# WKV stage of a decoder layer: exp(u) as a factor in fused operations, its products moved to VectorE, the second norm scaled on ScalarE

## The chip, the cores and the metric

One Trainium2 chip, 8 cores, each with one row of the batch (256 tokens of 512 channels). The metric is the device time of the slowest core in microseconds (us).

## What is computed

Three blocks, each followed by a residual sum and a layer norm over the 512 channels:

```python
x = layernorm(x + attention(x))          # 16 heads, decayed scores, RMS norm, gate, Wo
x = layernorm(x + wkv(k=x, v=ctx))       # the stage that is changed
x = layernorm(x + bitlinear_ffn(x))      # 512 -> 2048 -> 512, ternary weights
```

The middle one is a recurrence over the tokens, for each channel, with w = exp(-exp(time_decay)) and u = time_first. Without the running maximum of the reference, which only keeps numbers in range, it is

```python
aa[t+1] = w * aa[t] + exp(k[t]) * v[t]
bb[t+1] = w * bb[t] + exp(k[t])
y[t] = (aa[t] + exp(u + k[t]) * v[t]) / (bb[t] + exp(u + k[t]))
```

The third block begins with a second normalisation of its input (variance plus an epsilon), so the second layer norm needs two scales: one for the rows that are kept (x2) and one for the normed rows (xn) that feed the matmuls.

## The kernel before

Every core does all of one batch row. Attention runs over 8 pairs of heads; its matmuls are in fp32 split into a high and a low part (w_hi, w_lo, x_hi, x_lo), and TensorE is busy nearly throughout. Each engine has its own queue, an order written out by hand; semaphores with counts tie the queues together. Tokens lie in two tiles t = 0 and 1 of 128; the 512 channels in four groups c of 128. In the WKV stage the channels lie on the partitions (tile x1 is transposed by `turn`, L441, into the PSUM bank pj), and a unit (t, half) is two channel groups of one token tile, 128 x 256 numbers. For each unit:

- ScalarE (L782) makes two sets of exponentials from pj: ek1 = exp(k + min(-u, 0)) and ek2 = exp(k + min(u, 0)), two instructions each. So u is put in as a bias, and both sets are scaled alike.
- GpSimd (L1263) makes the products t1 = ek1 * ctx and t2 = ek2 * ctx.
- VectorE scans ek1 into bb (`key_states`) and t1 into aa (`value_states`), both L1045, one scan for each channel group; adds den = bb + ek2 (L1055) and num = aa + t2 (L1063).
- ScalarE makes rec = exp(-ln(den)) (`inverse`, L788 and L790).
- VectorE does one Newton step on the quotient: den = den * rec (`miss`, L1069), num = (den - 2) * num (`corrected`, L1075), num = num * rec (`negated_quotient`, L1080).
- TensorE transposes num back and adds it to x1 in PSUM bank sc (`x1_again` L528, `add_wkv` L533).

Then VectorE takes the statistics of sc (`x2_stats`, L1017 to L1089), GpSimd the reciprocal roots (L1237), VectorE writes xn (`x2_normed`, L1093) and later x2 (`x2_rows`, L1102) from PSUM, TensorE turns xn (`turn_normed`), and ScalarE and VectorE split it into xq_hi (L794) and xq_lo (L1097, `split_normed`). The feed-forward block is 8 steps s, four for each token tile: `fc(s)` (L570, 32 matmuls), gelu and square on ScalarE (L820, L824), `split_h(s)` on VectorE (hq_hi L1108, hq_lo L1110), `proj(s)` on TensorE (L589, L596), and a sum of squares on GpSimd (L1296).

While the last pair of heads ends, tile 0 is already in the WKV stage: `root_mean_square` (L1014), `x1_rows` (L1026), `x1_stats` and `x1_norm` (L1035) make x1 of a tile, and `mask_last`, `mix_last`, `gate_last` (L862), `split_u_last` (L869) and `last_output` belong to tile 1 of the last pair. TensorE's order around the change is in L504 to L551 and L607 to L618, VectorE's in L1155 to L1217, ScalarE's in L797 to L826, GpSimd's in L1265 to L1328. Two fillers keep TensorE at work: `column_sums` (L474), whose first three matmuls stand ahead of the first transpose, and `keep_warm` (L437), eight matmuls ahead of turn_normed(0) and three behind it. The x1 of tile 1 is turned ahead of add_wkv(0).

## Time and profile before

| | |
|---|---|
| runs | 209.03, 209.03, 208.18 us; median 209.03 |
| the profiled execution, its slowest core (6) | span 205.7 us, from the first to the last instruction |
| spans of the eight cores | 202.6 to 205.7 us |
| TensorE matmul, busy | 188.2 us (91%) |
| VectorE, busy | 151.6 us (74%) |
| ScalarE, busy | 125.2 us (61%) |
| GpSimd, busy | 38.2 us (19%) |
| mean granted clock of TensorE, core 6 | 0.986 |

The profile is of one execution on its slowest core. Its whole time isn't recorded apart from its span; the median of the runs is 3.3 us above the span. Times are from the start of the span. PE is TensorE, DVE VectorE, ACT ScalarE, POOL GpSimd; L and a number is a line of the kernel before. Two operations that follow one another on VectorE overlap by about 0.09 us, so what one adds to a queue is the distance from start to start.

### The profile page before, as it was taken

How to read it: one execution, taken by the hardware profiler on the slowest of the kernel's cores; microseconds unless marked ns; L12 is line 12 of the kernel's file. 1: busy time of each engine (PE TensorE's matmuls, PEld its weight loads, DVE VectorE, ACT ScalarE, POOL GpSimd, SP SyncE). 2: the span in 40 equal slices, each digit the busy share in tenths (PEclk: the TensorE clock that was granted, in tenths of full speed). 3: DMA queues.
4: the chain of work that ended last, by engine and by line, in shares of the span. 5: the costliest groups of instructions: out<-in, count | busy, mean ns of one | idle time of the engine just before them, and what ended most of it. 6: DMA issues, size and time to landing. Idle time of an engine off the chain costs nothing.

```text
span 205.7 us, 3882 instructions; the slowest of 8 cores (202.6 to 205.7 us)
## 1 busy us (share of the span) xinstructions
PE 188.2 (91%) x1515; PEld 167.2 (81%) x1515; DVE 151.6 (74%) x234; ACT 125.2 (61%) x204; POOL 38.2 (19%) x51
## 2 busy tenths in 40 slices
PE   7599999999999997999999999999977789999950
PEld 7499998999999897999889999999844377676620
DVE  0695967735837996897635998775689898967883
ACT  3997546738996945985899883653653483334200
POOL 5000000020020021002002002001453614544541
PEclk9879999999999999999999999999999999999997
DMA  5999999999649109986993800000000000000011
GB/s 118 290 315 331 357 331 348 325 315 315 233 153 292 69 0 277 280 356 186 320 356 131 347 0 0 2 3 0 0 3 0 0 0 3 0 3 0 6 51 51
DMA packets 7938, 31.73 MB, mean 154 GB/s; under 512 B 1008, under 2 KB 1008, under 8 KB 6896
## 3 DMA queue, kind: packets, MB, share of 16 engines
q1 hardware_dynamic: 7776, 30.96, 45.6%
q10 hardware_dynamic: 144, 0.52, 0.9%
q8 instruction: 12, 0.20, 0.4%
q14 instruction: 6, 0.05, 0.1%
HBM read 30.95 MB, written 0.52 MB: 153 GB/s over the span
## 4 chain that ended last, share of the span: by engine, by line
PE 53%; DVE 17%; DMA 13%; issue 7%; ACT 5%; POOL 2%; SPq 1%; POOLq 0%; DVEq 0%; ACTq 0%
PE pj L356 29%; DMA raw<-w_pairs 13%; PE y L596 4%; ACT tern L713 3%; DVE bb L1045 2%; PE y L414 2%; PE y L415 2%; PE y L416 2%; PE sc L365 2%; DVE wo_lo L881 2%; PE pj L570 2%; DVE hq_lo L1110 2%; PE ot L387 2%; DVE aa L1045 2%; DVE hq_hi L1108 2%
## 5 line engine op out<-in xcount | busy, mean ns | idle before, releaser
L356 PE MATMUL pj<-x_hi,w_hi 128*128 128x256 f32 x192 | 53.0, 294 | 2.3 <-ACT w_hi L731 2.2
L894 DVE TENSOR_TENSOR w_lo<-raw,w_hi 128x1024 fp32r<-128x1024 f32 x32 | 39.9, 1254 | 16.0 <-ACT w_hi L697 15.7
L356 PE MATMUL pj<-x_lo,w_hi 128*128 128x256 f32 x192 | 51.6, 288 | 0.0
L356 PE MATMUL pj<-x_hi,w_lo 128*128 128x256 f32 x192 | 51.2, 285 | 0.0
L356 PEld LDWEIGHTS pj<-x_hi,w_hi 128*128 128x128 f32 x192 | 35.7, 194 | 2.6 <-issue 2.3
L697 ACT ACTIVATE w_hi<-raw 128x1024 fp32r<-128x1024 f32 (+1 forms) x29 | 29.9, 1042 | 10.5 <-DMA raw<-w_pairs 10.2
L356 PEld LDWEIGHTS pj<-x_lo,w_hi 128*128 128x128 f32 x192 | 36.1, 197 | 0.0
L356 PEld LDWEIGHTS pj<-x_hi,w_lo 128*128 128x128 f32 x192 | 35.6, 194 | 0.0
L1244 POOL TENSOR_TENSOR sq_sum<-sq_sum,sq 128x512 f32<-128x512 f32 x6 | 8.3, 1375 | 116.7 <-ACT sq L659 116.7
L941 DVE SCALAR_TENSOR_TENSOR tern<-wf,thr,tern 128x1024 f16<-128x1024 f32 x16 | 20.4, 1281 | 2.1 <-ACT tern L713 2.1
L713 ACT ACTIVATE tern<-wf,thr 128x1024 f16<-128x1024 f32 x16 | 17.8, 1139 | 0.0
L356 PE MATMUL pj<-w_hi,x_hi 128*128 128x256 f32 x56 | 16.0, 285 | 1.6 <-ACT q_t L644 1.6
L705 ACT ACTIVATE dump<-wf 128x1024 bf16<-128x1024 f32 x16 | 16.9, 1056 | 0.6
L356 PE MATMUL pj<-w_hi,x_lo 128*128 128x256 f32 x56 | 15.8, 283 | 0.0
L356 PE MATMUL pj<-w_lo,x_hi 128*128 128x256 f32 x56 | 15.8, 283 | 0.0
L356 PEld LDWEIGHTS pj<-w_hi,x_hi 128*128 128x128 f32 x56 | 10.7, 191 | 2.0 <-issue 1.9
L596 PE MATMUL y<-tern,hq_lo 128*128 128x512 f16 x32 | 12.1, 378 | 0.0
L596 PE MATMUL y<-tern,hq_hi 128*128 128x512 f16 x32 | 12.1, 378 | 0.0
L356 PEld LDWEIGHTS pj<-w_hi,x_lo 128*128 128x128 f32 x56 | 10.7, 192 | 0.0
L356 PEld LDWEIGHTS pj<-w_lo,x_hi 128*128 128x128 f32 x56 | 10.7, 192 | 0.0
L841 DVE SCALAR_TENSOR_TENSOR gated<-g_t,ot 128x512 f32<-128x512 f32 x7 | 4.8, 685 | 7.0 <-ACT sq L659 7.0
L415 PE MATMUL y<-wo_hi,u_hi 128*128 128x512 f32 x24 | 9.5, 396 | 0.0
(195 smaller groups left out, 392.8 us busy)
## 6 DMA issues: line engine op xcount, KB each, us to landing
raw<-w_pairs SPq DMA_DIRECT2D x39, 512.0 KB, 8.9
wf<-w_ffn SPq DMA_DIRECT2D x8, 1024.0 KB, 12.6
xt<-x_t ACTq DMA_DIRECT2D x1, 512.0 KB, 5.4
raw<-w_pairs SPq DMA_DIRECT2D x2, 256.0 KB, 6.3
xr<-x_rows SPq DMA_DIRECT2D x1, 512.0 KB, 10.4
xt<-ctx_t SPq DMA_DIRECT2D x1, 512.0 KB, 11.0
out<-y_out SPq DMA_DIRECT2D x2, 256.0 KB, 2.0
small<-small_consts SPq DMA_DIRECT2D x1, 20.0 KB, 3.9
```

What stands on the lines that cost most here:

```text
L356: last = mm(bank[:, half * SEQ:(half + 1) * SEQ], a, b, start=i == 0, stop=i == len(order) - 1)
L365: mm(sc[:, i, 0:SEQ], k_t[:, i, 0:P], q_t[:, i, :], start=True, stop=True)
L415: mm(y[:, t, :], values_hi[:, i, c], hi[:, i, :], start=p == 0 and i == 0, stop=False)
L596: last = mm(y[:, t, :], h, w, start=start, stop=stop)
L697: fn(hi, come, ACT.Copy).then_inc(w_hi_ok, 1)
L705: fn(dump[:, :], wf[:, c % FC_SLOTS, h * HALF:(h + 1) * HALF], ACT.Abs, accum_out=abs_sum[:, c // FC_SLOTS, n % CHUNKS:n % CHUNKS + 1]).th ...
L713: fn(tern[:, c, s], wf[:, c % FC_SLOTS, s], ACT.Sign, scale=-1.0, bias=thr[:, k, 0:1]).then_inc(signed, 1)
L841: stt(gated[:, :, :].rearrange("p i t -> p (i t)"), g_t[:, :], 1.0, ot[:, :], ALU.add, ALU.mult).then_inc(gate_done, 1)
L894: tt(lo, part(p, j), hi.bitcast(F32), ALU.subtract).then_inc(w_split, 1)
L941: stt(tern[:, c, s], wf[:, c % FC_SLOTS, s], thr[:, k, 1:2], tern[:, c, s], ALU.is_lt, ALU.min).then_inc(terned, 1)
L1045: v.tensor_tensor_scan(to[:, c, start:end], ew[:, c:c + 1].broadcast_to([P, end - start]), src[:, c, start - 1:end - 1], to[:, c, start - ...
L1244: g_.tensor_tensor(sq_sum[:, :], sq_sum[:, :], sq[:, :], ALU.add).then_inc(sq_added, 1)
```

## The change

- There is one set of exponentials, ek = exp(k + k_bias), and eu = exp(u) for each channel, made once near the start on ScalarE. A fused operation on VectorE adds the own term: den = ek * eu + bb and num = ev * eu + aa (`with_own`), one instruction for each channel group instead of one for each unit. Each key scan waits for its own group's exponential. neg_u is capped so that exp(u) stays in range.
- The products ev = ek * ctx are made on VectorE, one for each unit; GpSimd makes none.
- The Newton step is on the reciprocal alone: rec = (den * rec - 2) * rec (`refined`), and then num * rec.
- The second norm is written by ScalarE, as Identity with a scale and a bias for each row, both for xn and for x2. VectorE makes the bias, -mean * rstd for both scales in one small operation (`x2_bias`), and GpSimd both reciprocal roots in one (`x2_scales`).
- The queues' orders are new. On VectorE mask_last(1) and gate_last(1) come earlier, the whole of tile 0's quotient comes ahead of x1_rows(1), and x1_norm(1) comes behind the statistics of x2, tile 0. On TensorE mix_last(1) comes ahead of the first transpose, the first three column sums behind last_output(1, HI), and add_wkv(0) ahead of the transpose of x1, tile 1.
- In SBUF, wf is placed ahead of w_hi and w_lo, and four buffers of the stage are two.

```diff
             squares_over_heads(1, sq_sum)
-            pe.wait_ge(rms_in_ok, 1)
-            column_sums(0, COL_CUT)
+            pe.wait_ge(evacuated, PROJ * PAIRS + 2)
+            mix_last(1)
 
             pe.wait_ge(ident_ok, 1)
-            pe.wait_ge(evacuated, PROJ * PAIRS + 2)
             pe.wait_ge(x1_ok, 1)
             turn(pj[:, 0, :], x1[:, 0, :], x1_turned)
-            mix_last(1)
             outputs(LAST - 2, (1,))
             squares_over_heads(1, sq)
             last_output(1, HI)
+            pe.wait_ge(rms_in_ok, 1)
+            column_sums(0, COL_CUT)
             last_output(1, LO)
...
             column_sums(COL_CUT, FT).then_inc(col_done, 1)
+            add_wkv(0)
             pe.wait_ge(x1_ok, 2)
             turn(pj[:, 1, :], x1[:, 1, :], x1_turned)
-            add_wkv(0)
             x1_again(1)
             keep_warm(IDLE_NORM)
             turn_normed(0)
...
+            act.wait_ge(bias_ok, 1)
+            fn(eu[:, :], neg_u[:, :], ACT.Exp, scale=-1.0).then_inc(eu_ok, 1)
...
-            def exponentials(to, bias, done, t, half):
+            def exponentials(t, half):
                 act.wait_ge(x1_turned, t + 1)
                 for c in (2 * half, 2 * half + 1):
-                    fn(to[:, c, tokens(t)], pj[:, t, c * P:(c + 1) * P], ACT.Exp, bias=bias[:, c:c + 1]).then_inc(done, 1)
+                    fn(ek[:, c, tokens(t)], pj[:, t, c * P:(c + 1) * P], ACT.Exp,
+                       bias=k_bias[:, c:c + 1]).then_inc(ek_ok, 1)
 
             def inverse(t, half):
 
                 r = unit(rec, t, half)
-                act.wait_ge(den_ok, unit_no(t, half))
+                act.wait_ge(den_ok, 2 * unit_no(t, half))
...
+            def x2_normed(t):
+                act.wait_ge(r_bias_ok, t + 1)
+                fn(xn[:, t, :], sc[:, t, :], ACT.Identity, scale=rstd[:, 1, t, 0:1],
+                   bias=r_bias[:, t, 0:1]).then_inc(xn_ok, 1)
+
+            def x2_rows(t):
+                fn(x2[:, t, :], sc[:, t, :], ACT.Identity, scale=rstd[:, 1, t, 1:2],
+                   bias=r_bias[:, t, 1:2]).then_inc(x2_ok, 1)
...
-            exponentials(ek1, u_neg, ek1_ok, 0, 0)
-            exponentials(ek2, u_min, ek2_ok, 0, 0)
             square_last(1)
-            exponentials(ek1, u_neg, ek1_ok, 0, 1)
+            exponentials(0, 0)
             split_u_last(1)
-            exponentials(ek2, u_min, ek2_ok, 0, 1)
+            exponentials(0, 1)
             inverse(0, 0)
             inverse(0, 1)
-            for half in range(2):
-                exponentials(ek1, u_neg, ek1_ok, 1, half)
-                exponentials(ek2, u_min, ek2_ok, 1, half)
+            exponentials(1, 0)
+            exponentials(1, 1)
+            x2_normed(0)
+            inverse(1, 0)
+            split_normed(0)
             act.wait_ge(col_done, 1)
             fn(col_sum[:, :], misc[:, :], ACT.Copy).then_inc(col_ok, 1)
-            inverse(1, 0)
-            split_normed(0)
             inverse(1, 1)
+            x2_rows(0)
...
+                if s == 1:
+                    x2_normed(1)
                 if s == 2:
                     split_normed(1)
+                    x2_rows(1)
...
-            ts(u_neg[:, :], fst, -1.0, 0.0, ALU.mult, ALU.min).then_inc(bias_ok, 1)
-            ts(u_min[:, :], fst, 0.0, None, ALU.min).then_inc(bias_ok, 1)
+            ts(neg_u[:, :], fst, -1.0, -U_CAP, ALU.mult, ALU.max).then_inc(bias_ok, 1)
+            dve.wait_ge(bias_ok, 1)
+            ts(k_bias[:, :], neg_u[:, :], U_FREE, 0.0, ALU.add, ALU.min).then_inc(bias_ok, 1)
...
+            def with_own(to, states_of, own, done, t, c):
+
+                stt(to[:, c, tokens(t)], own[:, c, tokens(t)], eu[:, c:c + 1], states_of[:, c, tokens(t)], ALU.mult,
+                    ALU.add).then_inc(done, 1)
+
+            def key_states(t, half):
                 for c in (2 * half, 2 * half + 1):
-                    start, end = t * P if t else 1, (t + 1) * P
-                    if t:
-                        dve.wait_ge(done, c + 1)
-                    v.tensor_tensor_scan(to[:, c, start:end], ew[:, c:c + 1].broadcast_to([P, end - start]),
-                                         src[:, c, start - 1:end - 1], to[:, c, start - 1:start] if t else 0.0, ALU.mult,
-                                         ALU.add).then_inc(done, 1)
-
-            def key_states(t, half):
-                states(bb, ek1, ek1_ok, 2 * unit_no(t, half), bb_ok, t, half)
+                    dve.wait_ge(ek_ok, KT * t + c + 1)
+                    states(bb, ek, bb_ok, t, c)
 
             def denominator(t, half):
-                dve.wait_ge(bb_ok, 2 * unit_no(t, half))
-                dve.wait_ge(ek2_ok, 2 * unit_no(t, half))
-                tt(unit(den, t, half), unit(bb, t, half), unit(ek2, t, half), ALU.add).then_inc(den_ok, 1)
+                for c in (2 * half, 2 * half + 1):
+                    dve.wait_ge(bb_ok, KT * t + c + 1)
+                    with_own(den, bb, ek, den_ok, t, c)
+
+            def weighted_values(t, half):
+                dve.wait_ge(ek_ok, 2 * unit_no(t, half))
+                tt(unit(ev, t, half), unit(ek, t, half), unit(xt, t, half), ALU.mult).then_inc(ev_ok, 1)
 
             def value_states(t, half):
-                states(aa, t1, t1_ok, unit_no(t, half), aa_ok, t, half)
+                dve.wait_ge(ev_ok, unit_no(t, half))
+                for c in (2 * half, 2 * half + 1):
+                    states(aa, ev, aa_ok, t, c)
 
             def numerator(t, half):
-                dve.wait_ge(aa_ok, 2 * unit_no(t, half))
-                dve.wait_ge(t2_ok, unit_no(t, half))
-                tt(unit(num, t, half), unit(aa, t, half), unit(t2, t, half), ALU.add).then_inc(num_ok, 1)
+                for c in (2 * half, 2 * half + 1):
+                    dve.wait_ge(aa_ok, KT * t + c + 1)
+                    with_own(num, aa, ev, num_ok, t, c)
...
-            def corrected(t, half):
-                n = unit(num, t, half)
-                dve.wait_ge(num_ok, unit_no(t, half))
+            def refined(t, half):
+
+                r = unit(rec, t, half)
                 dve.wait_ge(miss_ok, unit_no(t, half))
-                stt(n, unit(den, t, half), -2.0, n, ALU.add, ALU.mult).then_inc(corr_ok, 1)
+                stt(r, unit(den, t, half), -2.0, r, ALU.add, ALU.mult).then_inc(gain_ok, 1)
 
             def negated_quotient(t, half):
                 n = unit(num, t, half)
-                dve.wait_ge(corr_ok, unit_no(t, half))
+                dve.wait_ge(num_ok, 2 * unit_no(t, half))
+                dve.wait_ge(gain_ok, unit_no(t, half))
                 tt(n, n, unit(rec, t, half), ALU.mult).then_inc(wkv_ok, 1)
...
-                ts(var_e[:, 1, t, 1:2], mv[:, 1, t, 1:2], LN_EPS, None, ALU.add).then_inc(r_var2, 1)
-
-            def x2_normed(t):
+                ts(var_e[:, 1, t, 1:2], mv[:, 1, t, 1:2], LN_EPS, None, ALU.add).then_inc(r_var, 1)
+
+            def x2_bias(t):
+
                 dve.wait_ge(r_rstd, t + 1)
-                ts(xn[:, t, :], sc[:, t, :], mv[:, 1, t, 0:1], rstd[:, 1, t, 0:1], ALU.subtract, ALU.mult).then_inc(xn_ok, 1)
+                ts(r_bias[:, t, :], rstd[:, 1, t, :], mv[:, 1, t, 0:1], -1.0, ALU.mult, ALU.mult).then_inc(r_bias_ok, 1)
...
+            mask_last(1)
             root_mean_square(0)
             x1_rows(0)
             x1_stats(0)
-            mask_last(1)
             x1_norm(0)
+            gate_last(1)
             key_states(0, 0)
             dve.wait_ge(edges, 2)
+            dve.wait_ge(eu_ok, 1)
             denominator(0, 0)
-            gate_last(1)
+            weighted_values(0, 0)
             value_states(0, 0)
+            split_u_last(1)
             key_states(0, 1)
-            split_u_last(1)
-            root_mean_square(1)
             denominator(0, 1)
             numerator(0, 0)
+            root_mean_square(1)
+            weighted_values(0, 1)
+            value_states(0, 1)
+            numerator(0, 1)
             miss(0, 0)
+            refined(0, 0)
+            negated_quotient(0, 0)
+            miss(0, 1)
+            refined(0, 1)
+            negated_quotient(0, 1)
             x1_rows(1)
-            value_states(0, 1)
             x1_stats(1)
-            corrected(0, 0)
-            numerator(0, 1)
+            x2_stats(0)
             x1_norm(1)
-            miss(0, 1)
-            negated_quotient(0, 0)
-            corrected(0, 1)
-            negated_quotient(0, 1)
+            x2_bias(0)
             key_states(1, 0)
-            x2_stats(0)
             denominator(1, 0)
-            x2_normed(0)
+            weighted_values(1, 0)
             key_states(1, 1)
             denominator(1, 1)
             value_states(1, 0)
             split_normed(0)
+            numerator(1, 0)
+            weighted_values(1, 1)
             value_states(1, 1)
-            numerator(1, 0)
+            numerator(1, 1)
             miss(1, 0)
-            numerator(1, 1)
-            corrected(1, 0)
+            refined(1, 0)
+            negated_quotient(1, 0)
             miss(1, 1)
-            negated_quotient(1, 0)
-            corrected(1, 1)
+            refined(1, 1)
             negated_quotient(1, 1)
-            x2_rows(0)
             split_h(0)
             x2_stats(1)
-            x2_normed(1)
             split_h(1)
+            x2_bias(1)
             split_normed(1)
-            x2_rows(1)
...
+            def x2_scales(t):
+                pool.wait_ge(r_var, 2 * (t + 1))
+                inverse_root(rstd[:, 1, t, :], var_e[:, 1, t, :], 2).then_inc(r_rstd, 1)
 
             rms_scale(0)
             x1_scale(0)
-            for half in range(2):
-                weighted_values(t1, ek1, ek1_ok, t1_ok, 0, half)
-                if half:
-                    rms_scale(1)
-                weighted_values(t2, ek2, ek2_ok, t2_ok, 0, half)
+            rms_scale(1)
             x1_scale(1)
-
-            def normed_scale(t):
-                pool.wait_ge(r_var, t + 1)
-                inverse_root(rstd[:, 1, t, 0:1], var_e[:, 1, t, 0:1], 1).then_inc(r_rstd, 1)
-
-            def x2_scale(t):
-                pool.wait_ge(r_var2, t + 1)
-                inverse_root(rstd[:, 1, t, 1:2], var_e[:, 1, t, 1:2], 1).then_inc(r_rstd2, 1)
-
-            weighted_values(t1, ek1, ek1_ok, t1_ok, 1, 0)
-            weighted_values(t2, ek2, ek2_ok, t2_ok, 1, 0)
-            normed_scale(0)
-            weighted_values(t1, ek1, ek1_ok, t1_ok, 1, 1)
-            weighted_values(t2, ek2, ek2_ok, t2_ok, 1, 1)
-            x2_scale(0)
+            x2_scales(0)
...
             add_squares(0)
-            normed_scale(1)
-            x2_scale(1)
+            x2_scales(1)...
```

## Rows read from the trace of the kernel before

**Rows 1.** The page's chain that ended last, shares by engine
```profile
PE 53%; DVE 17%; DMA 13%; issue 7%; ACT 5%; POOL 2%; SPq 1%; POOLq 0%; DVEq 0%; ACTq 0%
```

**Rows 2.** VectorE in order of time: start, us, operation, [idle before it]
```profile
147.22 1.23 DVE L1045 TENSOR_TENSOR_SCAN bb<-ew,ek 128x127 f32<-128x127 f32 x2 [1.54 <-ACT ek L782]
...
150.36 0.70 DVE L1045 TENSOR_TENSOR_SCAN bb<-ew,ek 128x127 f32<-128x127 f32 x2
150.99 0.58 DVE L869 SCALAR_TENSOR_TENSOR w_lo<-gated,normw_half,w_hi 128x128 fp32r<-128x128 f32 x2
151.49 0.15 DVE L1014 TENSOR_SCALAR rms_in<-pj 128x1 f32<-128x1 f32 x1
151.56 0.41 DVE L1055 TENSOR_TENSOR den<-bb,ek 128x256 f32<-128x256 f32 x1
151.89 0.41 DVE L1063 TENSOR_TENSOR num<-aa,t 128x256 f32<-128x256 f32 x1
...
153.14 0.75 DVE L1026 SCALAR_TENSOR_TENSOR x<-y,rms,xr 128x512 f32<-128x512 f32 x1 [0.50 <-issue]
...
154.57 0.67 DVE L1017 BATCH_NORM_STATS2 stats<-x 128x6 f32<-128x512 f32 x1
...
155.58 0.43 DVE L1075 SCALAR_TENSOR_TENSOR num<-den,num 128x256 f32<-128x256 f32 x1
...
156.44 0.55 DVE L1035 TENSOR_SCALAR x<-x,mv,rstd 128x512 f32<-128x512 f32 x1
...
157.58 0.42 DVE L1075 SCALAR_TENSOR_TENSOR num<-den,num 128x256 f32<-128x256 f32 x1
158.03 0.42 DVE L1080 TENSOR_TENSOR num<-num,rec 128x256 f32<-128x256 f32 x1
158.40 1.85 DVE L1045 TENSOR_TENSOR_SCAN bb<-ew,bb,ek 128x128 f32<-128x128 f32 x2
...
164.46 0.85 DVE L1045 TENSOR_TENSOR_SCAN aa<-ew,aa,t 128x128 f32<-128x128 f32 x2
165.23 0.67 DVE L1097 SCALAR_TENSOR_TENSOR xq_lo<-pj,xq_hi 128x512 f16<-128x512 f32 x1
...
169.66 0.80 DVE L1102 TENSOR_SCALAR x<-sc,mv,rstd 128x512 f32<-128x512 f32 x1
170.38 0.47 DVE L1108 TENSOR_SCALAR hq_hi<-hid,h_scale 128x512 f16<-128x512 f32 x1
...
175.35 1.64 DVE L1110 SCALAR_TENSOR_TENSOR hq_lo<-hid,h_scale,hq_hi 128x512 f16<-128x512 f32 x1
```

**Rows 3.** TensorE in order of time, same columns
```profile
157.05 0.66 PE L441 MATMUL pj<-ident,x 128*128 128x128 f32 x4 [1.23 <-DVE x L1035]
...
159.92 1.89 PE L437 MATMUL ot<-tern,ones 128*128 128x512 f16 x8
...
170.34 0.39 PE L570 MATMUL misc<-xq_hi,tern 128*128 128x128 f16 x4
...
177.14 0.16 PE L589 MATMUL sc<-ones,hq_hi 128*128 128x1 f16 x1 [0.51 <-DVE hq_lo L1110]
```

**Rows 4.** ScalarE in order of time
```profile
157.74 0.62 ACT L782 ACTIVATE ek<-pj,u_neg 128x128 f32<-128x128 f32 x2 [4.87 <-PE pj L441]
```

**Rows 5.** GpSimd in order of time
```profile
151.72 1.33 POOL L1237 TENSOR_TENSOR rms<-rms_in,neg_half 128x1 f32<-128x1 f32 x1 [1.87 <-DVE rms_in L1014]
...
173.76 2.68 POOL L1296 TENSOR_TENSOR hsq_sum<-hsq_sum,hsq 128x512 f32<-128x512 f32 x2
```

**Rows 6.** Busy time by stretch; PEclk is the granted clock, 1.00 is 2.4 GHz
```profile
5.60:9.00 3.40, 1.11 (x11) 0.75 (x8) 2.21 (x6) 2.97 (x8) 0.00 (x0) 1.00 1.02 305
9.00:12.40 3.40, 3.40 (x16) 3.40 (x17) 3.37 (x4) 3.40 (x9) 0.00 (x0) 0.50 0.98 301
...
156.00:160.00 4.00, 2.86 (x15) 1.86 (x16) 3.86 (x9) 2.26 (x9) 1.94 (x3) 1.00 0.00 0
200.20:203.60 3.40, 0.00 (x0) 0.00 (x0) 2.27 (x5) 0.00 (x0) 0.55 (x1) 1.00 0.00 0
```

More of the change, by code:

```diff
@@ L1049, in key_states, with states @@
-            def key_states(t, half):
-                states(bb, ek1, ek1_ok, 2 * unit_no(t, half), bb_ok, t, half)
-            def denominator(t, half):
-                dve.wait_ge(bb_ok, 2 * unit_no(t, half))
-                dve.wait_ge(ek2_ok, 2 * unit_no(t, half))
-                tt(unit(den, t, half), unit(bb, t, half), unit(ek2, t, half), ALU.add).then_inc(den_ok, 1)
+            def states(to, src, done, t, c):
+                start, end = t * P if t else 1, (t + 1) * P
+                if t:
+                    dve.wait_ge(done, c + 1)
+                v.tensor_tensor_scan(to[:, c, start:end], ew[:, c:c + 1].broadcast_to([P, end - start]),
+                                     src[:, c, start - 1:end - 1], to[:, c, start - 1:start] if t else 0.0, ALU.mult,
+                                     ALU.add).then_inc(done, 1)
```

31 lines of the change are left out of this document (13 added, 18 removed).

## The prediction

> **What bounds the kernel now.** I read the page first. Its chain of waits is 53% TensorE, 17% VectorE and 13% DMA [rows 1]. The DMA part ends with the weights, so the place to look is the end of the span. There the order of time of VectorE shows an engine that is hardly ever idle from the first key scan at 147.22 to hq_lo of step 1 at 175.35 [rows 2], while TensorE waits for it: 1.23 us before the transpose of x1, tile 1, at 157.05, and 0.51 us before proj(1) at 177.14 [rows 3]. From proj(1) on TensorE is the bound again, up to the last step. So the change is worth what it moves the start of proj(1), and two things set that start: VectorE's queue, and the order in which TensorE takes its pieces between 157 and 177. The edits at the start of the kernel (one small exponential on ScalarE, one wait between two small VectorE operations) stand at nothing: the chain there is loads and projections, and the change leaves their order alone. If that cover were gone they would cost 0.15 us each, the size of the small operation of L1014 [rows 2].
>
> **Prices, all as start to start.** A pair of scans of tile 0 is 0.63 us (150.36 to 150.99), of tile 1 0.77 (164.46 to 165.23). A 128x256 product or sum is 0.33 (151.56 to 151.89). One that waits for the operation just ahead of it is 0.45 (157.58 to 158.03). The new fused operation is a 128x128 scalar_tensor_tensor with a scalar from a column, which is the form of L869: a pair is 0.50 (150.99 to 151.49) [rows 2]. It is not in the trace in this use; its lower bound is half a 128x256 operation, 0.17, its upper one a whole, 0.33; I take 0.25, the row of the same shape. Statistics with their small operations are 1.01 (154.57 to 155.58), x1_rows 0.78, x1_norm 0.55 [rows 2].
>
> **GpSimd's products go.** Where a GpSimd product ran beside a scan, the pair took 1.23 us instead of 0.70 (147.22), and 1.85 instead of 0.85 (158.40) [rows 2]. The change removes eight products from GpSimd and adds four to VectorE at 0.33. Two of VectorE's pairs pay about 0.5 and 1.0 for it, and two more lie in the same overlap.
>
> **Up to x1_rows(1).** In TensorE's queue mix_last(1) takes the place of three column sums ahead of the first transpose, which comes 0.2 us later, so ScalarE's first exponential ends near 147.1 and the first key scan, which now waits for one exponential and not two, starts at 147.2 as before. gate_last(1) is then done ahead of it. From there to x1_rows(1) VectorE has: four pairs of scans 2.52, four pairs of fused operations (denominator and numerator of two units) 2.00, two products 0.66, the split of u 0.50, rms_in 0.07, and for each unit miss, refined, quotient at 0.45, 0.45, 0.33, together 2.46; the values' scans wait twice for their product, 0.24. Sum 8.45: x1_rows(1) at 155.65. The reciprocal root of rms on GpSimd took 1.33 us beside dense VectorE work at 151.72 [rows 5]; here it lies in denser work still, and either waits for a gap or makes one. Its bounds are nothing and the 1.33 whole; I take 0.4, nearer the lower, since it has until x1_rows(1) to find its gap: 156.05, where it was 153.14. **x1_rows(1) is 2.9 us later**, the price of putting the whole of tile 0's quotient first.
>
> **Up to the transpose of x1, tile 1.** x1_rows 0.78, its statistics 1.01, the statistics of x2 with one more small operation 1.08, x1_norm 0.55: 159.5. The transpose was at 157.05 [rows 3], and is **2.4 us later**. ScalarE's exponentials follow 0.7 behind it as before (157.74) [rows 4], one instead of two is waited for, so the key scans of tile 1 start at 160.6 against 158.40.
>
> **Up to split_normed(0).** Three pairs of scans 2.31, two fused pairs 1.00, a product 0.33: 3.64, so 164.25 against 165.23 [rows 2], **1.0 earlier**: the contention is gone and xn is on ScalarE. ScalarE makes xn by 161.9: four exponentials from 160.2 at 0.62 for two, less their overlap, 161.2, and 0.6 for xn, an estimate from the same row as it has four times the elements of one and is no dearer a form [rows 4]; between 0.4 and 0.9 nothing behind it changes.
>
> **Up to the last quotient.** split_normed 0.58, two fused pairs 1.00 and the other unit's product 0.45, scans 0.77, twice 1.23: 5.3, and 0.3 for the copy of the first squares on GpSimd. split_h(0) comes at 169.85, before 170.38 after x2_rows (0.72) [rows 2]; x2_rows has gone to ScalarE, which has 0.6 us for it before its table load, since gelu(0) finds its step waiting either way. The last quotient ends near 169.95, 0.2 later than it did, and TensorE's fc(2) starts at 170.55 against 170.34. Then split_h(0) takes 1.2 (hq_hi 0.47, hq_lo as x1_rows, the same form and size, 0.75), the statistics 1.1, and split_h(1) 1.2 again: hq_lo(1) is done by 173.4. Between 170.34 and 177.14 TensorE has 6.8 us with 0.51 idle [rows 3]; without the idle, as hq_lo(1) is in time, proj(1) starts at 176.85, and xn of tile 1 has to be there when proj(0) ends near 174.3: x2_bias behind split_h(1) at 173.4, ScalarE 0.6, so 174.2. **Without anything else the change gains 0.3 us.**
>
> **What it costs on TensorE.** Before, TensorE ran out of column sums at 155.8, 1.23 ahead of 157.05. They follow on the split of u, which is now at 149.4 by the sum above and was at 150.99 [rows 2], so they end near 154.1. Between that and the transpose at 159.5 there is little: only the two halves of add_wkv(0), about 1 us in 5.4. In the kernel before, between 156 and 160, TensorE was busy 2.86 of 4.00 at a granted clock of 1.00 [rows 6]. At the start of the kernel TensorE was busy 1.11 us of 3.40 and the granted clock then was 0.50 for the next 3.40 [rows 6]. I take it that the same happens here: the clock falls to 1.2 GHz while TensorE waits for x1_norm(1). Behind that wait stand, in TensorE's order, the transpose, x1_again(1), and eight idle matmuls (1.89 us, [rows 3]), some 3.0 us in all, before turn_normed(0). 3.4 us at half clock lose 1.7. At full clock turn_normed(0) starts at 162.5, xq_hi is there 1.3 later (0.7 from a transpose to ScalarE, [rows 3, 4], and 0.6 as for xn) at 163.8, and VectorE, which stands at split_normed(0) in its queue from 164.25, has 0.4 us of slack. So VectorE is held 1.3 us, and everything behind it: numerators, quotients, fc(2), proj(1). **Sum: 1.3 − 0.3 = 1.0 us slower.** Bounds: a loss of 0.4 or less is hidden whole (0.3 faster), and all 3.0 us at half clock lose 3.0, of which 2.6 show (2.3 slower).
>
> The profiled execution has a span of 205.7 us and the median of the runs is 209.03, so 3.3 us lie around the span; I add the sum to the median: 209.03 + 1.0 = 210.0.
>
> **Rivals.**
> 1. The clock holds. For it: at 200.20 to 203.60 TensorE did nothing and the row still has 1.00 [rows 6], so a gap does not act at once. Then 208.7, or 208.2 if GpSimd's root costs nothing too. Chance 0.25.
> 2. The slower end: x2_bias(1), a tiny operation on VectorE, comes behind split_h(1) just when GpSimd begins the addition of squares that x2_scales(1) held back; two of these took 2.68 [rows 5], and hq_lo beside them took 1.64 us [rows 2]. If the tiny operation is held for one addition, 1.3 us, then xn, the transpose and fc(3) are late by that, since x2_bias no longer has anything ahead of xn to hide it. With the clock held 210.0, with it fallen 211.3. It decides only if the root of x2, tile 1, is ready less than 1.3 us before split_h(1) ends; no row shows so small an operation beside an addition. Chance 0.15. The page "SBUF — State Buffer" of the Trainium skill (Who interferes with whom) counts a tensor_scalar from SBUF to SBUF among the operations that can take the port pair shared with GpSimd, and says that the later of the two then fully blocks: by that rule the tiny operation is held, and the sum would be 1.3 us higher in either case.
> 3. Everything gains: the fused operations near 0.17 and the roots free. Sixteen times 0.08 is 1.3, half of it ahead of x1_rows(1), which also shortens TensorE's wait, and the clock holds: 207.4. Chance 0.1.
> The change could also leave the stage's end where it is because quotients wait for GpSimd roots; nothing in the rows asks for that.
>
> **How the numbers follow.** The forecast, a fallen clock on at least one of the slowest cores, has 0.5; eight cores take part and the slowest counts, which is why I put it above rival 1. About 0.5% or 1.05 us is what a measurement can tell from no change. Rival 3 and the lower end of rival 1 give faster 0.16. The rest of rival 1, and the forecast with losses of up to 1.7 us, give same 0.39. The forecast's deeper half, and rival 2, give slower 0.45. The range takes rival 1 in whole and reaches up to all but the worst of the fallen clock: 208.0 to 211.6.
>
> **What would show it.** Right: no GpSimd products; pairs of key scans at 0.6 to 0.9 throughout; x1_rows(1) some 3 us after where it was, relative to the first key scan; TensorE with a gap of 2.5 us or more before the transpose of x1, tile 1; a granted clock of 0.50 in the stretch behind it; VectorE idle before xq_lo for ScalarE's xq_hi. Wrong: a clock of 1.00 all through the stage, or fused operations well off 0.25, or proj(1) waiting for x2_bias.

## The result, and the profile after

The changed kernel takes 212.06 us (median of 4 runs, 211.74 to 212.34), the kernel before 208.82 in its 4 runs: a ratio of 1.0149, with a 95% interval of 1.0121 to 1.0178. That is 3.2 us slower, beyond the upper end of the range. Measured again on another chip, the same two kernels gave 1.0161 [1.0128, 1.0195]. A ratio is worked out from fast executions alone, without those in which one die runs at a low clock throughout (some 220 us here), so it need not be the quotient of the two medians given.

The profiled execution took 211.82 us; its slowest core (5) has a span of 209.7 us and the eight cores 205.2 to 209.7. First the page of the changed kernel: busy time, the granted clock in 40 slices, and the chain that ended last.

```profile
PE 190.2 (91%) x1515; PEld 168.3 (80%) x1515; DVE 149.3 (71%) x244; ACT 125.8 (60%) x201; POOL 30.1 (14%) x41
...
PEclk9889999999999999999999999999996699999997
...
PE 56%; DVE 16%; DMA 13%; issue 7%; ACT 6%; SPq 0%; POOL 0%; POOLq 0%; DVEq 0%; ACTq 0%
```

VectorE has less to do than it had (151.6 us before) and so has GpSimd (38.2 before); against [rows 1] the chain has moved from VectorE and GpSimd to TensorE. And PEclk has two slices of 6 near 160 us, where the stage lies. The two profiled cores are compared from one mark, rms_in of tile 0, which is at 142.27 here and was at 141.68, so a time below is 0.59 later than its like before for nothing that this stage does.

VectorE of the changed kernel in order of time, the same columns as in [rows 2]:

```profile
147.85 0.73 DVE L1060 TENSOR_TENSOR_SCAN bb<-ew,ek 128x127 f32<-128x127 f32 x2
148.50 0.59 DVE L1066 SCALAR_TENSOR_TENSOR den<-ek,eu,bb 128x128 f32<-128x128 f32 x2
149.01 0.41 DVE L1081 TENSOR_TENSOR ev<-ek,xt 128x256 f32<-128x256 f32 x1
...
156.61 0.74 DVE L1042 SCALAR_TENSOR_TENSOR x<-y,rms,xr 128x512 f32<-128x512 f32 x1
...
160.61 0.23 DVE L1121 TENSOR_SCALAR r_bias<-rstd,mv 128x2 f32<-128x2 f32 x1 [0.59 <-POOL rstd L1264]
161.62 0.86 DVE L1060 TENSOR_TENSOR_SCAN bb<-ew,bb,ek 128x128 f32<-128x128 f32 x2 [0.79 <-ACT ek L785]
...
167.28 0.69 DVE L1125 SCALAR_TENSOR_TENSOR xq_lo<-pj,xq_hi 128x512 f16<-128x512 f32 x1 [1.91 <-ACT xq_hi L807]
...
171.92 0.85 DVE L1103 SCALAR_TENSOR_TENSOR rec<-den,rec 128x256 f32<-128x256 f32 x1
172.88 0.42 DVE L1109 TENSOR_TENSOR num<-num,rec 128x256 f32<-128x256 f32 x1
...
175.99 0.75 DVE L1134 SCALAR_TENSOR_TENSOR hq_lo<-hid,h_scale,hq_hi 128x512 f16<-128x512 f32 x1
176.66 1.23 DVE L1121 TENSOR_SCALAR r_bias<-rstd,mv 128x2 f32<-128x2 f32 x1
```

TensorE in order of time, against [rows 3]:

```profile
156.75 0.71 PE L534 MATMUL sc<-neg_ident,num 128*128 128x128 f32 x4 [0.61 <-DVE num L1109]
160.07 1.11 PE L442 MATMUL pj<-ident,x 128*128 128x128 f32 x4 [2.61 <-DVE x L1051]
160.97 1.92 PE L529 MATMUL sc<-x,ident 128*128 128x512 f32 x2
162.68 3.49 PE L438 MATMUL ot<-tern,ones 128*128 128x512 f16 x8
166.01 0.60 PE L442 MATMUL pj<-ident,xn 128*128 128x128 f32 x4
...
173.91 0.39 PE L571 MATMUL misc<-xq_hi,tern 128*128 128x128 f16 x4
...
178.76 0.66 PE L442 MATMUL pj<-ident,xn 128*128 128x128 f32 x4 [0.97 <-ACT xn L798]
...
181.04 0.17 PE L590 MATMUL sc<-ones,hq_hi 128*128 128x1 f16 x1
```

Busy time by stretch of the changed kernel (length, TensorE, weight load, VectorE, ScalarE, GpSimd; then the granted clock), against [rows 6]:

```profile
155.70:159.10 3.40, 1.15 (x8) 0.76 (x7) 3.15 (x8) 0.00 (x0) 0.53 (x1) 1.00 0.00 0
159.10:162.50 3.40, 2.43 (x6) 1.40 (x7) 1.96 (x8) 1.28 (x5) 0.95 (x2) 0.50 0.00 0
162.50:165.90 3.40, 3.40 (x9) 1.29 (x8) 2.87 (x9) 1.36 (x3) 0.00 (x0) 0.50 0.00 0
165.90:169.30 3.40, 3.36 (x44) 2.62 (x43) 1.98 (x6) 2.60 (x6) 0.00 (x0) 1.00 0.00 0
```

GpSimd, against [rows 5], and the ScalarE operation that comes behind the held one:

```profile
152.52 0.66 POOL L1264 TENSOR_TENSOR rms<-rms_in,neg_half 128x1 f32<-128x1 f32 x1 [6.83 <-DVE rms_in L1030]
...
171.89 0.61 POOL L1301 COPY hsq_sum<-hsq 128x512 f32<-128x512 f32 x1 [11.32 <-ACT hsq L836]
175.64 0.86 POOL L1264 TENSOR_TENSOR rstd<-var_e,neg_half 128x2 f32<-128x2 f32 x1 [3.15 <-DVE var_e L1116]
176.48 1.39 POOL L1304 TENSOR_TENSOR hsq_sum<-hsq_sum,hsq 128x512 f32<-128x512 f32 x1
...
177.93 0.78 ACT L798 ACTIVATE xn<-sc,r_bias,rstd 128x512 f32<-128x512 f32 x1 [4.86 <-DVE r_bias L1121]
```

What the reader is to see. Times of rows stand as in the rows; 0.59 is taken off where a time is set beside its like before or beside the forecast.

- The transpose of x1, tile 1, is at 159.48, where it was 157.05. TensorE has 1.15 us of work in the 3.40 us around its wait, and then a granted clock of 0.50 for 6.8 us. All of what stands ahead of turn_normed(0) falls into it: the transpose, x1_again(1) and the eight idle matmuls take from 160.07 to 166.01, where turn_normed(0) starts. That is 5.94 us for what takes 3.08 at full clock (159.88 to 162.96 in e1_fill below), so 2.9 us are lost.
- VectorE feels it twice: the key scans of tile 1 are 0.4 us late through the slower transpose, and then it stands 1.91 us before xq_lo. Less the 0.59 it starts at 166.69, against a forecast of 164.25 without the clock: 2.44 us.
- In the last Newton step the `refined` beside GpSimd's copy takes 0.85 instead of 0.42. fc(2) starts at 173.32, where it was 170.34. From xq_lo to there it is 0.33 us more than the forecast, which had 0.3 for the copy already: the copy and the longer waits between `refined` and the quotient cost that much more.
- x2_bias(1), 128x2 numbers, takes 1.23 us; the same operation took 0.23 at 160.61. GpSimd's addition of squares begins 0.18 us ahead of it, and it ends when the addition does. ScalarE's xn starts behind it at 177.93, and TensorE stands 0.97 us before the transpose, where it had no wait.
- proj(1) is at 180.45 against 177.14: 3.31 us later. In the forecast's terms: −0.29 as forecast without anything else, +2.44 clock, +0.33 as above, +0.97 GpSimd's addition, and −0.14 left over.
- The clock is not low for the same time on every core. In this execution it stood at 0.50 for 6.8 us on cores 0, 3 and 5, and for 3.4 us on the other five. Cores 0 and 5 have spans of 209.2 and 209.7 us, cores 2 and 6, which reach the mark as late as they do, 208.2 each.

### The profile page after: what moved, and what is told of

It reads as the page before. It is cut to its first block, busy times and chain, and to the rows that moved or that the text cites. A ratio compares the mean times of both kernels' runs of the same rounds, so it can differ in the third digit from the quotient of the medians.

```text
span 209.7 us, 3872 instructions; the slowest of 8 cores (205.2 to 209.7 us)
## 1 busy us (share of the span) xinstructions
PE 190.2 (91%) x1515; PEld 168.3 (80%) x1515; DVE 149.3 (71%) x244; ACT 125.8 (60%) x201; POOL 30.1 (14%) x41
## 4 chain that ended last, share of the span: by engine, by line
PE 56%; DVE 16%; DMA 13%; issue 7%; ACT 6%; SPq 0%; POOL 0%; POOLq 0%; DVEq 0%; ACTq 0%
PE pj L357 28%; DMA raw<-w_pairs 13%; PE y L597 4%; ACT tern L714 3%; PE y L415 2%; PE y L416 2%; PE y L417 2%; PE sc L366 2%; DVE wo_lo L896 2%; PE ot L571 2%; PE pj L571 2%; PE ot L388 2%; PE ot L438 2%; PE ot L357 1%; DVE hq_lo L1134 1%
```

## The experiments

Eleven kernels ran, in three groups, each group on another chip. Each ratio is to the kernel before on the same chip, where that one took 207.4 to 207.7 us; the change itself stands at 1.0149 and, repeated, at 1.0161. Line numbers in rows of experiments are those of their own kernels, a few lines on from the changed one.

The times of whole executions scatter by half a per cent, and so hide small costs. The traces are sharper. The table gives, for every core of each profiled execution, the time from the mark (rms_in of tile 0) to the start of proj(1), in us, sorted by how long the granted clock stood at 0.50 in the stage (in e1_fill and e3_both this is a later fall than in the others). In brackets is the number of cores. From proj(1) to the end every core took 28.6 to 28.9 us in every kernel, so nothing behind it makes up for a loss or adds to it.

| kernel | clock never low | low for 3.4 us | low for 6.8 us |
|---|---|---|---|
| before | 35.45 to 35.48 (8) | | |
| after | | 37.50 to 37.60 (5) | 38.65 to 38.77 (3) |
| e11_after | | 37.25 to 37.60 (4) | 38.25 to 38.76 (4) |
| e1_fill | 36.16 to 36.17 (5) | 36.52 to 36.60 (3) | |
| e2_bias_first | | 37.09 to 37.30 (7) | 38.39 (1) |
| e3_both | 35.86 to 35.87 (3) | 36.52 to 36.60 (5) | |
| e4_no_idle | | 36.62 and 36.75 (2) | 36.10 to 36.63 (4); two more with 10.2 us in two falls, 37.05 and 37.06 |
| e5_pool_wait | | 36.40 to 36.60 (5) | 37.42 to 37.89 (3) |
| e6_patched | 35.15 to 35.16 (8) | | |
| e7_order | 33.42 to 33.43 (4) | 33.66 to 34.33 (4) | |
| e8_gap_before | | 35.45 to 35.94 (7) | 35.92 (1) |
| e9_bias_up | 32.76 to 32.77 (5) | 33.62 to 33.65 (3) | |
| e10_pool_products | 34.08 to 34.09 (7) | 34.74 (1) | |

The mark itself lies between 138 and 143 us, differently on each core and in each execution, and most of the scatter of the whole times comes from there. On the four cores that reach it last it is at 140.8 to 141.7 in the kernel before, 141.9 to 142.3 in the changed kernel and 140.6 to 141.3 in e11_after, which is the same kernel: the edits at the start show no cost.

### Ten more idle matmuls in the gap (e1_fill)

```diff
             add_wkv(0)
+            keep_warm(10)
             pe.wait_ge(x1_ok, 2)
             turn(pj[:, 1, :], x1[:, 1, :], x1_turned)
```

> Ten filler matmuls (2.2 us at full clock) go into TensorE's 2.6 us gap ahead of the transpose of x1, tile 1; nothing else changes. Theory 1 (the fallen clock is what holds VectorE at xq_lo): the granted clock is 1.00 through the stage on every core, TensorE's transpose, x1_again and eight idle matmuls take 3.0 us and not 6.1, VectorE's wait of 1.91 us before xq_lo falls to 0.2 or less, and the time falls by 1.6 to 2.0 us, to about 210.2. Rival (VectorE waits there for ScalarE's xn and exponentials, whatever the clock): the wait stays near 1.5 us and the time above 211.5.

Measured: 209.13 us, ratio 1.0068 [1.0046, 1.0091]. TensorE of e1_fill, slowest core (7), in order of time:

```profile
157.10 2.32 PE L438 MATMUL ot<-tern,ones 128*128 128x512 f16 x10
159.88 0.66 PE L442 MATMUL pj<-ident,x 128*128 128x128 f32 x4 [0.45 <-DVE x L1052]
160.37 1.02 PE L529 MATMUL sc<-x,ident 128*128 128x512 f32 x2
161.23 1.89 PE L438 MATMUL ot<-tern,ones 128*128 128x512 f16 x8
162.96 0.60 PE L442 MATMUL pj<-ident,xn 128*128 128x128 f32 x4
```

TensorE does more work that nobody reads, and the kernel is faster by 1.7 us (1.0149 less 1.0068, of 208). The transpose comes when it came, but what follows it takes half the time, and VectorE's wait before xq_lo is gone. The two ratios leave that gain uncertain by some 0.8 us either way; the table says what the fall cost: proj(1) comes 2.6 us earlier (36.16 against 38.77) than on the core whose clock was low for 6.8 us, and 1.4 earlier than on those with 3.4. On three cores, not the slowest, the clock falls a second time, about ten microseconds later, and costs 0.4 us there.

### x2_bias(1) ahead of split_h(1) (e2_bias_first)

```diff
             x2_stats(1)
-            split_h(1)
             x2_bias(1)
+            split_h(1)
```

> x2_bias(1) goes ahead of split_h(1) in VectorE's queue; nothing else changes. Theory 2 (the tiny operation is held by GpSimd's addition of squares, and xn, the transpose and fc(3) with it): r_bias takes 0.25 us and not 1.23, the transpose of xn, tile 1, follows proj(0) at once instead of 0.97 us later, and the time falls by 0.9 to 1.1 us, to about 211.0. Rival (the hold only moves to hq_hi and hq_lo of step 1, or VectorE's wait for the root takes its place): the time stays within 0.3 us of 212.06.

Measured: 210.75 us, ratio 1.0128 [1.0086, 1.017]. The hold did not go. VectorE of e2_bias_first, slowest core (5):

```profile
175.86 1.22 DVE L1121 TENSOR_SCALAR r_bias<-rstd,mv 128x2 f32<-128x2 f32 x1 [0.81 <-POOL rstd L1264]
```

and GpSimd of the same kernel:

```profile
175.12 0.70 POOL L1264 TENSOR_TENSOR rstd<-var_e,neg_half 128x2 f32<-128x2 f32 x1 [3.15 <-DVE var_e L1116]
175.78 1.26 POOL L1304 TENSOR_TENSOR hsq_sum<-hsq_sum,hsq 128x512 f32<-128x512 f32 x1
```

The wait for the root is followed by the hold, since GpSimd starts its next operation 0.08 us before VectorE, told by the root's semaphore, starts its own. The expected 1 us did not come: by the table the edit wins 0.3 us (37.30 against 37.60), as the held operation starts and ends a little earlier. In both places that were tried, here and in the changed kernel, the operation comes just behind the root and meets the addition. e5_pool_wait changes what follows the root on GpSimd.

### Both edits (e3_both)

The edits of e1_fill and e2_bias_first together.

> Both edits. If the two costs are apart they add: 2.6 to 3.1 us less than the changed kernel, 209.0 to 209.4, the kernel before within 0.3%. If one hides the other, about 210.2.

Measured: 209.14 us, ratio 1.0065 [1.0048, 1.0082], no better than the fill alone. Busy time by stretch of e3_both, slowest core (0), and then its chain:

```profile
167.60:171.00 3.40, 1.77 (x18) 1.40 (x16) 3.09 (x8) 2.17 (x4) 0.87 (x1) 1.00 0.00 0
171.00:174.40 3.40, 3.40 (x36) 3.40 (x35) 2.52 (x6) 0.00 (x0) 1.73 (x2) 0.50 0.02 5
```

```profile
171.10 3.40 PE misc L572 x32
...
176.87 1.79 PE ot L572 x32
```

Once the first fall is filled, a second one shows: TensorE waits for the two quotients of tile 1, has 1.77 us of work in 3.40, and fc(2) takes 3.40 us where fc(3) takes 1.79. Of these 1.6 us 0.7 reach proj(1) (36.60 against 35.87 on the cores without the second fall), as those cores wait 0.67 us for xn of tile 1 in its stead. In the changed kernel, core 5, TensorE had come out of its first fall shortly before, and no second one followed. The kernel is no test of whether the two costs add, as it was meant to be, since e2's edit does not remove the hold; the 0.3 us that it does win are there again (35.87 against 36.16).

### No idle matmuls behind the gap (e4_no_idle)

```diff
-IDLE_NORM, IDLE_SPLIT = 8, 3
+IDLE_NORM, IDLE_SPLIT = 0, 3
```

> The eight idle matmuls behind x1_again(1) are left out (they feed nothing). Theory 1: they run at half clock, 3.5 us of the 6.1 ahead of turn_normed(0). Without them turn_normed(0) waits for xn alone, near 163.1 on the profile's slowest core instead of 166.2, VectorE's wait before xq_lo is 0.3 us or less, and the time falls by 1.2 to 1.9 us unless the clock, with less work to lift it, stays at 0.50 into fc(0) and fc(1); then by 0.5 to 1.2. Rival (what holds is not TensorE): no change beyond 0.3 us.

Measured: 209.56 us, ratio 1.0083 [1.0057, 1.0109]. That is 1.4 us, within the forecast: taking away eight matmuls wins nearly what adding ten wins. The clock still falls, and the transpose still takes 1.11 us, but the eight fillers, 3.49 us at half clock, no longer stand ahead of turn_normed(0), which now waits only 0.19 us for xn. Adding and removing filler agree in the cause: work of TensorE at half clock in front of turn_normed(0), and not the late x1_norm(1) by itself, which is as late in both.

### GpSimd waits for x2_bias (e5_pool_wait)

```diff
             x2_scales(1)
+            pool.wait_ge(r_bias_ok, BT)
             for s in range(1, STEPS):
                 add_squares(s)
```

> GpSimd waits for r_bias of tile 1 before it adds the squares of step 1; nothing else changes. In the run with x2_bias(1) ahead of split_h(1) the tiny operation still took 1.22 us, as the addition began 0.08 us before it. Theory 2 (the hold by the addition costs the path about 1 us): r_bias takes 0.25 us or less, TensorE's wait before the transpose of xn, tile 1, falls from 0.97 us to 0.2 or less, and the time falls by 0.7 to 1.0 us against the changed kernel: 1.010 to 1.012 of the kernel before. Rival (TensorE waits anyway, for ScalarE): 1.014 or more.

Measured: 210.32 us, ratio 1.0119 [1.0088, 1.015]. VectorE of e5_pool_wait, slowest core (2):

```profile
175.95 0.22 DVE L1121 TENSOR_SCALAR r_bias<-rstd,mv 128x2 f32<-128x2 f32 x1
```

1.23 us has become 0.22, TensorE no longer waits before the transpose of xn, and nobody misses the addition, which starts 0.45 us after GpSimd is free. The gain by the ratios, 0.6 to 0.9 us, is within their intervals. The table gives its size: 1.0 us on the cores with 3.4 us of low clock (36.60 against 37.60) and 0.9 between the slowest cores, with 6.8 (37.89 against 38.77). So the hold costs what was expected, and it costs it beside either fall.

The page "SBUF — State Buffer" of the Trainium skill (Who interferes with whom) says that a tensor_scalar can run in a mode that takes the port pair which VectorE shares with GpSimd, and that the one that comes second then "fully blocks". These rows agree: 1.23 and 1.22 us with the addition ahead, 0.22 without.

### All three removed (e6_patched)

The edits of e1_fill and e5_pool_wait, and fillers where the second fall comes (`keep_warm` gets a second argument, the bank it writes; misc is free once ScalarE has copied the column sums).

```diff
             def add_wkv(t, between=0):
                 for c in range(KT):
+                    if c == 2:
+                        keep_warm(between, misc[:, :])
...
                 if s == 0:
-                    add_wkv(1)
+                    pe.wait_ge(col_ok, 1)
+                    keep_warm(4, misc[:, :])
+                    add_wkv(1, 4)
```

> The ten fillers, the GpSimd wait, and eight more filler matmuls around the two halves of add_wkv(1), where TensorE waited 0.5 and 1.0 us and the granted clock fell a second time on some cores of the runs with fillers (fc(2) took 3.2 to 3.4 us there and not 1.79). Theory: no fall of the clock anywhere in the stage, fc(2) 1.8 us on every core, r_bias 0.25 us, and the time at 0.998 to 1.003 of the kernel before, so that the three costs are the whole of the loss. Rival (something else holds as well, such as VectorE's later x1_rows): 1.005 or more.

Measured: 207.80 us, ratio 1.0001 [0.9982, 1.002]. No core's clock falls in the stage. Busy time by stretch of e6_patched, slowest core (7), where the first fall was and where the second:

```profile
158.00:162.00 4.00, 3.55 (x17) 1.64 (x16) 3.01 (x11) 1.64 (x5) 1.48 (x2) 1.00 0.00 0
...
166.00:170.00 4.00, 4.00 (x48) 2.97 (x45) 3.72 (x10) 3.72 (x5) 0.86 (x1) 1.00 0.00 0
```

With the arithmetic and the order of the change, and without the fallen clock and the hold, the kernel is as fast as before. So these are the whole loss. The forecast had 0.3 us of gain in this case. The interval (0.4 us either way) is too wide for it, but the table has it on all eight cores: proj(1) at 35.16 from the mark, where it was 35.46. With this the sum closes from runs alone: −0.30, +2.6 for the clock (after against e1_fill) and +1.0 for the hold (e1_fill against e6_patched) are the 3.3 us of the slowest core.

### The change's arithmetic in an order nearer to the old one (e7_order)

TensorE turns tile 1 ahead of add_wkv(0) as before, GpSimd waits as in e5_pool_wait, and VectorE's queue is mixed again. Of its new order (- is the change):

```diff
-            negated_quotient(0, 0)
-            miss(0, 1)
-            refined(0, 1)
-            negated_quotient(0, 1)
             x1_rows(1)
+            value_states(0, 1)
             x1_stats(1)
+            miss(0, 0)
+            numerator(0, 1)
             x1_norm(1)
+            miss(0, 1)
+            refined(0, 0)
+            refined(0, 1)
+            negated_quotient(0, 0)
+            negated_quotient(0, 1)
             key_states(1, 0)
+            x2_stats(0)
```

root_mean_square(1) comes ahead of value_states(0, 0), x2_bias(0) behind key_states(1, 1), the quotients of tile 1 are interleaved likewise, and x2_bias(1) comes ahead of split_h(1).

> The changed kernel's arithmetic in the kernel before's order of work: x1_rows(1) and x1_norm(1) between the parts of tile 0's quotient, the transpose of x1, tile 1, ahead of add_wkv(0), the Newton steps of two units interleaved, and the GpSimd wait; no fillers. Theory 3 (the order, not the arithmetic, makes the loss): TensorE's wait for the transpose is 1.5 us or less, the clock holds at 1.00, and since two passes over PSUM (0.7 us each) and GpSimd's hold on the scans (about 2.7 us) have left VectorE against 2.8 us of added products and fused operations, proj(1) starts 0.5 to 1.5 us earlier than in the kernel before: 0.993 to 0.998 of it. Rival (the arithmetic itself is dearer on VectorE): 1.003 or more.

Measured: 206.50 us, ratio 0.9942 [0.992, 0.9965]: about 1.2 us faster than the kernel before, and faster than the change by 2%. TensorE of e7_order, slowest core (3):

```profile
156.75 0.66 PE L442 MATMUL pj<-ident,x 128*128 128x128 f32 x4 [1.56 <-DVE x L1051]
...
159.95 1.89 PE L438 MATMUL ot<-tern,ones 128*128 128x512 f16 x8
163.07 0.66 PE L442 MATMUL pj<-ident,xn 128*128 128x128 f32 x4 [1.23 <-ACT xn L798]
```

The gap before the transpose is 1.56 us instead of 2.61, and turn_normed(0) now waits for ScalarE's xn with 1.23 us to spare on TensorE. The clock still fell on four cores of this run, though not on the slowest. By the table proj(1) comes 2.0 us earlier than before on the cores without a fall and 1.1 to 1.8 on the others, so a fall still costs up to 0.9. The expectation of 0.5 to 1.5 us was about right for the cores with a fall and too low for the others, and the clock of 1.00 that it had came on half of the cores. The edits were made together; how the gain divides among them was not measured.

### A gap in the kernel before (e8_gap_before)

```diff
-            column_sums(COL_CUT, FT).then_inc(col_done, 1)
+            column_sums(FT - 1, FT).then_inc(col_done, 1)
```

> The kernel before with 12 of its 16 column sums left out (so the mean correction of the output uses only four of them), which opens a gap of about 4 us on TensorE ahead of the transpose of x1, tile 1, with VectorE's work as it was. Theory 1: the clock falls on most cores behind that gap, turn_normed(0) comes after 6 us of half-speed work instead of 3, and the time rises by 1 to 2.5 us. Rival (a gap alone costs nothing; the changed kernel's loss came with the later x1_norm): within 0.4 us of the kernel before.

Measured: 207.81 us, ratio 1.0011 [0.9986, 1.0035]. TensorE of e8_gap_before, slowest core (6), and then its stretches:

```profile
156.83 1.12 PE L441 MATMUL pj<-ident,x 128*128 128x128 f32 x4 [3.82 <-DVE x L1035]
157.74 1.91 PE L533 MATMUL sc<-neg_ident,num 128*128 128x128 f32 x8
...
163.19 0.66 PE L441 MATMUL pj<-ident,xn 128*128 128x128 f32 x4 [0.70 <-DVE xn L1093]
```

```profile
152.60:156.60 4.00, 0.41 (x2) 0.00 (x0) 3.48 (x9) 0.04 (x1) 1.60 (x3) 1.00 0.00 0
156.60:160.00 3.40, 3.17 (x13) 2.96 (x14) 2.96 (x7) 2.02 (x9) 1.32 (x2) 0.50 0.02 5
```

This kernel leaves out 12 of the 16 column sums, and so computes something else. The gap brings the clock down, on all eight cores, and the time stays within its interval. The expectation was right about the clock and wrong about the price: turn_normed(0) waits for VectorE's xn, and TensorE, 1.14 us ahead of it in the kernel before, is still 0.70 ahead. By the table the fall costs nothing on five cores; on the three where the transpose itself runs at half clock (1.11 or 1.12 us, as on this one) it costs 0.45 to 0.5 us, presumably through ScalarE's exponentials, which wait for that transpose. So a fallen clock costs here only what it puts on the path. That the changed kernel pays more because TensorE gets to turn_normed(0) with no wait left to hide in is read from its rows and from e4_no_idle; no run takes it apart further.

### The change once more (e11_after)

The changed kernel without an edit, beside the two below.

> The changed kernel unaltered, beside the two variants on one chip. 1.012 to 1.018 of the kernel before; the granted clock falls on every core ahead of the transpose of x1, tile 1, and r_bias of tile 1 takes 1.2 us.

Measured: 210.39 us, ratio 1.0161 [1.0128, 1.0195], with a fallen clock on all cores and r_bias of tile 1 at 1.23 us, as expected.

### x2_bias(0) earlier (e9_bias_up), and products on GpSimd (e10_pool_products), both on e7_order

```diff
+            x2_bias(0)
             key_states(1, 1)
-            x2_bias(0)
```

> The variant in the kernel before's order, with x2_bias(0) ahead of the second pair of key scans, so that ScalarE makes xn of tile 0 about 0.7 us earlier. In that variant VectorE waited 0.57 us for xq_hi ahead of xq_lo. Theory: that wait goes and the time falls by 0.3 to 0.6 us, to 0.991 to 0.993 of the kernel before. Rival (the wait is covered by the steps behind it, where TensorE is the bound again): 0.994, no difference that can be told.

Measured: 206.16 us, ratio 0.9939 [0.9917, 0.9961]: no difference from e7_order that the times can tell. The slowest core's wait before xq_lo was 0.60 us, as it was 0.57, but there the clock had fallen and the eight idle matmuls took 2.65 us ahead of turn_normed(0), while e7_order's slowest core had no fall. Like compared with like, the theory holds: on the five cores without a fall the wait is gone, and proj(1) comes at 32.76 from the mark instead of 33.42; on the others it comes at 33.62 to 33.65 instead of 33.66 to 34.33. The earlier bias wins 0.7 us in the stage. The whole time does not show it, and its interval includes the 0.993 that was expected.

In e10_pool_products the four ev products go from VectorE to GpSimd:

```diff
+            def weighted_values(t, half):
+                pool.wait_ge(ek_ok, 2 * unit_no(t, half))
+                g_.tensor_tensor(unit(ev, t, half), unit(ek, t, half), unit(xt, t, half), ALU.mult).then_inc(ev_ok, 1)
```

> The variant in the kernel before's order, but with the four products back on GpSimd, beside VectorE's scans and fused operations. Theory (the products belong on VectorE: GpSimd holds VectorE for 0.5 us a product, more than the 0.33 it saves): the key scans beside a product take 1.2 to 1.9 us a pair again, value scans wait for GpSimd's later products, and the time rises by 0.3 to 1.2 us against that variant: 0.996 to 1.000. Rival (the move of the products is what made VectorE late): it falls, 0.991 or less.

Measured: 206.29 us, ratio 0.9944 [0.9922, 0.9967], no difference either. VectorE of e10_pool_products, slowest core (7):

```profile
146.71 1.29 DVE L1060 TENSOR_TENSOR_SCAN bb<-ew,ek 128x127 f32<-128x127 f32 x2
...
150.12 0.72 DVE L1060 TENSOR_TENSOR_SCAN bb<-ew,ek 128x127 f32<-128x127 f32 x2
...
157.21 1.33 DVE L1060 TENSOR_TENSOR_SCAN bb<-ew,bb,ek 128x128 f32<-128x128 f32 x2
...
160.03 1.35 DVE L1060 TENSOR_TENSOR_SCAN bb<-ew,bb,ek 128x128 f32<-128x128 f32 x2
```

Three of four pairs take some 0.5 us more (they take 0.73 and 0.85 in the changed kernel), 1.5 us in all, and VectorE saves four products at 0.33, 1.3 us. For VectorE the trade is nearly even. In the table proj(1) is 0.7 us later than in e7_order on cores without a fall (34.09 against 33.42), within what was expected, but only one core has a fall here where four had one there (up to 34.33). So by the times neither place is better, and by the traces VectorE is, by 0.7 us, as long as the clock holds.

## Why the prediction was right and wrong

The forecast was 210.0 us with a range of 208.0 to 211.6, and 212.06 was measured. Two steps failed, the size of the loss to the clock and the term for x2_bias(1), which was put at nothing. The sums of the queues up to the transpose held.

**What bounds the stage: right.** The loss came between the first key scan and proj(1), in TensorE's order and VectorE's queue, as said.

**The first key scan: right.** 147.2 forecast, 147.26 measured (from the mark). gate_last(1) came ahead of it and moved it by 0.1 at most.

**Prices on VectorE: right.** The fused pair is 0.51 from start to start (148.50 to 149.01), forecast 0.50; key scans stay between 0.73 and 0.86. `refined` to the quotient is 0.53 instead of 0.45, perhaps as the quotient waits for two semaphores, which no run tests. The root of rms took 0.66 us and held nobody up that the trace shows, where 0.4 was put.

**x1_rows(1) and the transpose: right, in part by luck.** 156.02 measured against 156.05; the transpose at 159.48 against 159.5. Up to x1_rows(1) the 0.4 for the root was put for nothing, and the scans, fused operations and quotients together took 0.3 more than their sum; the two cancel.

**The clock falls: right in kind, too small in size.** This is the step that failed first: "3.4 us at half clock lose 1.7", of which 1.3 was to show. On core 5 the clock stayed low for 6.8 us, so that 2.9 us were lost and 2.44 reached VectorE; e1_fill puts it at 2.6 at proj(1). The deep bound, 3.0 lost and 2.6 shown, was nearly the value. On the five cores where it was low for 3.4 us the fall cost 1.4 us, so the forecast's term was right for them. But the slowest core counts, and three of eight cores (four in e11_after) had the long fall; on a core that is late in any case it sets the time. e1_fill and e4_no_idle show that this term is the clock, e8_gap_before that a fall costs only what it puts on the path.

**The slack of 0.4 us: right.** Of 2.9 us lost 2.44 showed, a slack of 0.5.

**x2_bias(1) at nothing: wrong.** The second step that failed. The hold by one addition was a rival, with its size (1.3 forecast, 1.0 measured) and its place, but with a chance of 0.15, as if it were doubtful that the root is ready less than 1.3 us before split_h(1) ends. By the forecast's own times that was certain: the root waits for the statistics, split_h(1) follows them on VectorE, and it takes 1.2. In the trace the root is ready at 176.50 and split_h(1) ends at 176.74, 0.24 later. The addition follows the root at once on GpSimd, so here and in e2_bias_first the small operation meets it.

**The two as alternatives: wrong.** The forecast and the rival were summed only with the small loss, 211.3. They have separate causes: e5_pool_wait takes the hold away, about 1.0 us, beside a fall of either length. A deep loss with the hold, 2.3 and 1.3 above the median, was never written down; it would have been 212.6, and the measured 212.06 lies below it. The range ended at 211.6 for want of that sum: either step alone would have stayed within it.

**The gain without anything else, 0.3 us: right** at proj(1), by e6_patched (35.16 against 35.46 on all eight cores), though its 0.33 for the copy and the waits and the −0.14 left over show that not each of its terms was; the whole time is too coarse to show it.

What stays open is why the clock stays low for 6.8 us on some cores and 3.4 on others, and whether e7_order would gain from fillers as well: its cores with a fall are up to 0.9 us behind the others, but no such kernel was run.

## What to carry to other kernels

When a change delays what TensorE waits for, sum not only the delay but the work that stands behind the wait at half clock, its fillers too, and reckon with the longer fall, since the slowest core is timed. When a small VectorE operation waits for a result of GpSimd, look at what GpSimd does next: here a large addition held the small operation until it was done, and a wait on GpSimd took the hold away where another place in VectorE's queue did not. Costs with separate causes are to be added before they are called rivals. And when variants differ by less than the times scatter, compare core with core from a mark inside the trace, those with a fallen clock with each other and those without.

## What the runs showed of the hardware that was not expected

- In one execution of the changed kernel the granted clock was 0.50 for 6.8 us on three cores and for 3.4 us on five, behind the same wait (four and four in e11_after); and with this fall filled, the two short waits for the quotients of tile 1 were followed on some cores by another, 3.40 us long (e3_both).
- A 128x2 operation took 0.22 us alone and 1.23 beside a 128x512 addition of GpSimd that had begun 0.08 or 0.18 us earlier.
- A root of 128x1 beside dense VectorE work took 0.66 us here and 1.33 in the kernel before [rows 5].
- ScalarE wrote xn and x2 (128x512, a scale and a bias for each row, from PSUM) in 0.80 and 0.77 us, against the 0.60 of xq_hi of the same size.
